# The last stage of a decoder block with merged elementwise operations, normalisations on ScalarE and a one-input scaling on GpSimd

## The edit

The probabilities get eight buffers in place of four. The two score banks become one tile of two banks; the row maximum and the reciprocal of the row sum each take two units in one instruction. Square, cube, tanh and GELU work on 1024 columns in place of 512, and the maximum of the GELU on all 2048. The two layer normalisations go from VectorE (subtract, multiply) to ScalarE (scale and bias), for which VectorE computes -mean/std per row. GpSimd's scaling changes from a product with a broadcast second tensor to a product with a scalar per partition. Each engine's list has a new order; two units of the first product move to the next period. The diff, cut to its core (ScalarE's new list is left out; the old lists stand in the kernel above):

```diff
--- before.py
+++ after.py
@@ -1387,12 +1387,12 @@
             nmax, esum, rsum = (tb(n, [P, UN]) for n in ("nmax", "esum", "rsum"))
-            Pb = tb("Pb", [P, 4, 512])
+            Pb = tb("Pb", [P, UN, 512])
...
             am2, amc2, rec2, qs2, inv2 = (tb(n, [P, 1]) for n in ("am2", "amc2", "rec2", "qs2", "inv2"))
-            amp = tb("amp", [P, NB])
+            shift1, shift2 = tb("shift1", [P, 1]), tb("shift2", [P, 1])
...
-            pS = [tbank("pS0"), tbank("pS1")]
+            pS = ts.enter_context(nc.psum_tensor("pS", [P, 2, 512], F32))
...
+            def halves(m):
+                return slice(m * 1024, (m + 1) * 1024)
...
             def period(p):
+                    nxt, cur, b, c, d = tile(p, -1), tile(p, 0), tile(p, 1), tile(p, 2), tile(p, 3)
+                    if c is not None:
+                        product1(c, 2)
+                    if cur is not None:
+                        scores(cur, 1)
+                    if c is not None:
+                        product1(c, 3)
+                    if b is not None:
+                        values(b)
+                    if cur is not None:
+                        probabilities(cur, 0)
+                    if d is not None:
+                        hq_by_channel(d, 0)
+                    if cur is not None:
+                        scores(cur, 2)
+                    if d is not None:
+                        hq_by_channel(d, 1)
+                    if cur is not None:
+                        probabilities(cur, 1)
+                        probabilities(cur, 2)
+                        scores(cur, 3)
+                        probabilities(cur, 3)
+                    if d is not None:
+                        product2(d, 0)
+                    if cur is not None:
+                        probabilities(cur, 4)
+                    if d is not None:
+                        product2(d, 1)
+                    if cur is not None:
+                        ctx_by_key(cur)
+                    if b is not None:
+                        xq_by_channel(b)
+                    if cur is not None:
+                        probabilities(cur, 5)
+                    if nxt is not None:
+                        scores(nxt, 0)
+                    if b is not None:
+                        product1(b, 0)
+                    if cur is not None:
+                        probabilities(cur, 6)
+                    if b is not None:
+                        product1(b, 1)
+                    if cur is not None:
+                        probabilities(cur, 7)
...
-                    at(act, "T_full", t, UN, u - 3)
-                    act.activation(Pb[:, u % 4, :], pS[u % 2][:, :], ACT.Exp, bias=nmax[:, u:u + 1],
+                    at(act, "T_full", t, UN, u + 1 - UN)
+                    act.activation(Pb[:, u, :], pS[:, u % 2, :], ACT.Exp, bias=nmax[:, u:u + 1],
...
-                def squares(t, n):
-
-                    at(act, "h", t, NB, n + 1)
-                    if n == 0:
+                def squares(t, m):
+
+                    at(act, "h", t, NB, 2 * m + 2)
+                    if m == 0:
                         at(act, "hq", t, 1, 0)
-                    act.activation(hh[:, cols(n)], h[:, cols(n)], ACT.Square, scale=float(np.sqrt(0.044715)))\
+                    act.activation(hh[:, halves(m)], h[:, halves(m)], ACT.Square, scale=float(np.sqrt(0.044715)))\
                         .then_inc(sem("hsq"), 1)
 
-                def tanhs(t, n):
-                    at(act, "hcube", t, NB, n + 1)
-                    act.activation(hh[:, cols(n)], hh[:, cols(n)], ACT.Tanh, scale=GELU_C).then_inc(sem("htanh"), 1)
+                def tanhs(t, m):
+                    at(act, "hcube", t, 2, m + 1)
+                    act.activation(hh[:, halves(m)], hh[:, halves(m)], ACT.Tanh, scale=GELU_C).then_inc(sem("htanh"), 1)
+
+                def norm(t, rs, sh, dst, n, done):
+                    at(act, "shift" + n, t, 1, 1)
+                    act.activation(dst[:, :], row(xacc, t), ACT.Identity, bias=sh[:, 0:1], scale=rs[:, 0:1])\
+                        .then_inc(sem(done), 1)
+
+                def queries(t):
+                    at(act, "S_full", t, UN, 0)
+                    norm(t, rstd1, shift1, qn, "1", "qn")
+
+                def rows_normalised(t):
+                    at(act, "roundedxq", t, 1, 0)
+                    norm(t, rstd2, shift2, xn, "2", "xn")
...
-                    at(pool, "rsum", t, UN, u + 1)
-                    pool.tensor_tensor(Pb[:, u % 4, :], Pb[:, u % 4, :], rsum[:, u:u + 1].to_broadcast([P, 512]),
-                                       ALU.mult).then_inc(sem("Pn"), 1)
+                    wait_apart(pool, sem("mhalf"), 1, sem("rsum"), t * UN + (u + 1))
+                    pool.tensor_scalar(Pb[:, u, :], Pb[:, u, :], rsum[:, u:u + 1], None, ALU.mult).then_inc(sem("Pn"), 1)
...
+                    nxt, cur, b, d = tile(p, -1), tile(p, 0), tile(p, 1), tile(p, 3)
+                    if cur is not None:
+                        normalise(cur, 0)
+                    if nxt is not None:
+                        rstd(nxt, ve1, rstd1, "1")
+                    if cur is not None:
+                        normalise(cur, 1)
+                        normalise(cur, 2)
+                    if b is not None:
+                        rstd(b, ve2, rstd2, "2")
+                    if cur is not None:
+                        normalise(cur, 3)
+                        normalise(cur, 4)
+                        normalise(cur, 5)
+                        normalise(cur, 6)
+                    if d is not None:
+                        result(d)
+                    if cur is not None:
+                        normalise(cur, 7)
...
-                def norm(t, mv, rs, dst, n, done):
+                def shift(t, mv, rs, dst, n):
+
                     at(dve, "rstd" + n, t, 1, 1)
-                    dve.tensor_scalar(dst[:, :], row(xacc, t), mv[:, 0:1], rs[:, 0:1], ALU.subtract, ALU.mult)\
-                        .then_inc(sem(done), 1)
-
-                def queries(t):
-                    at(dve, "S_full", t, UN, 0)
-                    norm(t, mv1, rstd1, qn, "1", "qn")
-
-                def maximum(t, u):
-                    at(dve, "S_full", t, UN, u + 1)
-                    dve.tensor_reduce(nmax[:, u:u + 1], pS[u % 2][:, :], AX.X, ALU.max, negate=True)\
-                        .then_inc(sem("nmax"), 1)
-
-                def sum_inverse(t, u):
-                    at(dve, "P", t, UN, u + 1)
-                    dve.reciprocal(rsum[:, u:u + 1], esum[:, u:u + 1]).then_inc(sem("rsum"), 1)
+                    dve.scalar_tensor_tensor(dst[:, :], mv[:, 0:1], -1.0, rs[:, 0:1], ALU.mult, ALU.mult)\
+                        .then_inc(sem("shift" + n), 1)
+
+                def maximum(t, j):
+                    at(dve, "S_full", t, UN, 2 * j + 2)
+                    dve.tensor_reduce(nmax[:, 2 * j:2 * j + 2], pS[:, :, :], AX.X, ALU.max, negate=True)\
+                        .then_inc(sem("nmax"), 2)
+
+                def sum_inverse(t, j):
+                    at(dve, "P", t, UN, 2 * j + 2)
+                    dve.reciprocal(rsum[:, 2 * j:2 * j + 2], esum[:, 2 * j:2 * j + 2]).then_inc(sem("rsum"), 2)
...
-                def cube(t, n):
-
-                    at(dve, "hsq", t, NB, n + 1)
-                    dve.scalar_tensor_tensor(hh[:, cols(n)], hh[:, cols(n)], 1.0, h[:, cols(n)], ALU.add, ALU.mult)\
+                def cube(t, m):
+
+                    at(dve, "hsq", t, 2, m + 1)
+                    dve.scalar_tensor_tensor(hh[:, halves(m)], hh[:, halves(m)], 1.0, h[:, halves(m)], ALU.add, ALU.mult)\
                         .then_inc(sem("hcube"), 1)
 
-                def gelu(t, n):
-
-                    at(dve, "htanh", t, NB, n + 1)
-                    dve.scalar_tensor_tensor(h[:, cols(n)], hh[:, cols(n)], 1.0, h[:, cols(n)], ALU.add, ALU.mult)\
+                def gelu(t, m):
+
+                    at(dve, "htanh", t, 2, m + 1)
+                    dve.scalar_tensor_tensor(h[:, halves(m)], hh[:, halves(m)], 1.0, h[:, halves(m)], ALU.add, ALU.mult)\
                         .then_inc(sem("gelu"), 1)
 
-                def gelu_max(t, n):
-                    at(dve, "gelu", t, NB, n + 1)
-                    dve.tensor_reduce(amp[:, n:n + 1], h[:, cols(n)], AX.X, ALU.max, apply_absolute_value=True)\
-                        .then_inc(sem("amp"), 1)
+                def gelu_max(t):
+                    at(dve, "gelu", t, 2, 2)
+                    dve.tensor_reduce(am2[:, :], h[:, :], AX.X, ALU.max, apply_absolute_value=True)\
+                        .then_inc(sem("amhq"), 1)
...
+                    nxt, cur, b, c, d = tile(p, -1), tile(p, 0), tile(p, 1), tile(p, 2), tile(p, 3)
+                    if nxt is not None:
+                        statistics(nxt, st1, mv1, ve1, "1", 64.0)
+                    if c is not None:
+                        hidden(c, 1)
+                        hidden(c, 2)
```

(142 more changed lines are left out.)

## The computation

```python
x = x + delta_net(layernorm(x), ...)
x = x + xattn(layernorm(x), ctx, ctx)
x = x + ffn(layernorm(x), w1, w2)

def xattn(q, k, v):              # 8 heads; the 256..512 tokens and channels regrouped by reshape
    qk = einsum('bdm,bdn->bmn', qh, kh) * scale
    return einsum('bmn,bcn->bcm', softmax(qk), vh)

def ffn(x, w1, w2):              # 512 -> 2048 -> 512
    return bitlinear(new_gelu(bitlinear(x, w1)), w2)

def bitlinear(x, w):             # rows of x rounded to 8 bits by their maximum, w to -1, 0, 1
    return einsum('bsd,hd->bsh', activation_quant(x), w_q) * scale
# new_gelu(x) = 0.5 x (1 + tanh(c (x + 0.044715 x^3)))
```

## Baseline

| | |
|---|---|
| time, median of 3 runs | 3684.01 us (3678.67 to 3690.62) |
| the profiled execution's own time | 3685.38 us |
| its span | 3683.6 us |
| busy over the span: TensorE, VectorE, ScalarE, GpSimd | 93%, 61%, 47%, 48% |
| the five last slices of 40 (92.1 us each): TensorE, VectorE, in tenths | 77776, 88887 |

### Its profile

One profiled execution on the slowest core, in us unless ns is written; L12 is line 12 of the kernel. 1 busy time (PEld: TensorE's weight loads), 2 busy tenths in 40 slices (PEclk: granted clock), 3 DMA queues, 4 the chain that ended last, 5 costly groups with the idle time before them and its releaser, 6 DMA issues. The chain is left out here.

```text
span 3683.6 us, 63704 instructions
## 1 busy us (share of the span) xinstructions
PE 3429.0 (93%) x19816; PEld 2046.2 (56%) x19846; DVE 2236.5 (61%) x3984; ACT 1744.3 (47%) x4467; POOL 1755.0 (48%) x3100
## 2 busy tenths in 40 slices
PE   5899999999999999999999999999999999677776
PEld 4465566555556565656665666565655566233333
DVE  3555555665555555556556666555655555488887
ACT  2344444444444444444444444444444444365554
POOL 0455555555555555545555555555555554233332
PEclk9999999999999999999999999999999999788887
DMA  3211111112111111112111111121111110400000
GB/s 125 81 52 52 52 52 52 52 42 78 47 52 52 52 52 52 52 61 70 44 46 47 52 52 52 63 75 52 52 52 53 52 52 17 155 16 9 9 9 15
DMA packets 112328, 193.49 MB, mean 53 GB/s; under 512 B 54384, under 2 KB 54512, under 8 KB 101872
## 3 DMA queue, kind: packets, MB, share of 16 engines
q1 hardware_dynamic: 111984, 189.21, 15.2%
HBM read 172.39 MB, written 16.79 MB: 51 GB/s over the span
## 5 line engine op out<-in xcount | busy, mean ns | idle before, releaser
L502 PE MATMUL A<-xt,wqkv_sb 128*128 128x512 f32 x2048 | 993.8, 629 | 10.7 <-DMA cw<-in_convw 9.0
L1014 DVE SCALAR_TENSOR_TENSOR cv<-A,cw,cv 128x511 f32<-128x511 f32 (+2 forms) x768 | 574.0, 747 | 444.4 <-ACT cv L790 426.2
L502 PEld LDWEIGHTS A<-xt,wqkv_sb 128*128 128x128 f32 x2048 | 404.1, 203 | 443.9 <-issue 435.1
L1252 POOL TENSOR_TENSOR gle<-con,cur 128x512 f32<-128x512 f32 x128 | 135.1, 1077 | 1030.0 <-PE A L513 1030.0
L577 PE MATMUL A<-wout_sb,yT 128*128 128x512 f32 x1024 | 463.8, 596 | 11.1 <-ACT yT L858 11.1
L553 PE MATMUL A<-wz_sb,xt 128*128 128x512 f32 x1024 | 458.6, 596 | 14.3 <-DVE cv L1014 7.8
L1279 POOL TENSOR_TENSOR Xs<-Xs,Xd 128x126 f32<-128x126 f32 (+22 forms) x992 | 391.9, 395 | 77.7
L1276 POOL TENSOR_TENSOR Xd<-As,Xs 128x126 f32<-128x126 f32 (+22 forms) x992 | 383.3, 386 | 78.9 <-DVE As L1070 8.2
L804 ACT ACTIVATE th<-cv 128x512 f32<-128x512 f32 x256 | 161.7, 632 | 433.6 <-DVE cv L1014 433.6
L790 ACT ACTIVATE cv<-A,cw 128x512 f32<-128x512 f32 x256 | 175.5, 685 | 366.0 <-PE A L502 348.1
L553 PEld LDWEIGHTS A<-wz_sb,xt 128*128 128x128 f32 x1024 | 191.6, 191 | 250.2 <-issue 250.2
(11 more groups left out here) (183 smaller groups left out, 6416.3 us busy)
## 6 DMA issues: line engine op xcount, KB each, us to landing
wqkv_sb<-in_wqkv SPq DMA_DIRECT2D x64, 1024.0 KB, 6.5
wz_sb<-in_wz SPq DMA_DIRECT2D x32, 1024.0 KB, 7.3
wout_sb<-in_wout SPq DMA_DIRECT2D x32, 1024.0 KB, 6.1
wn<-in_wffn SPq DMA_DIRECT2D x32, 320.0 KB, 3.3
a_x<-in_x SPq DMA_DIRECT2D x4, 1024.0 KB, 5.4
xT_scratch<-xts SPq DMA_DIRECT2D x4, 1024.0 KB, 3.9
xt<-xT_scratch SPq DMA_DIRECT2D x4, 1024.0 KB, 4.9
b_xacc<-in_x SPq DMA_DIRECT2D x4, 1024.0 KB, 5.4
```

Source lines behind the costliest of these rows:

```text
L502: last = pe.matmul(slot(kind, m)[:, :], wqkv_sb[:, k, n * P:(n + 1) * P], xt[:, k, :], start=(k == 0), stop=(k == HC - 1))
L1014: ins = dve.scalar_tensor_tensor(o, slot(kind, m)[:, 0:T - j], cw[:, par, n, TAPS - 1 - j:TAPS - j], o, ALU.mult, ALU.add)
L1252: pool.tensor_tensor(gle[:, c % 2, :, :], le, per_head(cur[:, par, GLOG, c, :]), ALU.mult)\
```

## Forecast, written ahead of the run

VectorE's list was taken to bound the last stage: 2.5 us less work and 0.7 less waiting cut its 30.73 us period by 3.2 to about 27.5; over 15 full periods 48 us, giving 3636 us, 80% range 3614 to 3662.

## Measured

Faster: a run takes 1.4% less time than it did.

| | before | after |
|---|---|---|
| time, median | 3687.03 us (4 runs) | 3634.38 us (3631.79 to 3635.43, 4 runs) |
| ratio to before | 1 | 0.9859, 95% interval 0.984 to 0.9879 |
| span of the profiled execution | 3683.6 us | 3633.3 us |
| first to last residual addition, 15 periods | 449.0 us | 399.7 us |

The kernel became faster by 52.7 us. In the two traces the stretch between the first and the last of VectorE's 16 residual additions accounts for 49.3 of the 50.3 us of span.

What follows compares the result with a forecast made beforehand.

Steps and rivals of the forecast that it cites:

- VectorE's list sets the period: Last stage: VectorE, fullest at 25.64 of 30 us, with fixed order and some 4.4 us of waits, sets the 30.73 us period.
- Moving the normalisations: Last stage: two normalisations leave VectorE for ScalarE, two shifts of about 0.3 us come back; 1.4 us net a period.
- Merging: VectorE, last stage: a dozen fewer large instructions and four fewer reciprocals, fixed part about 0.22 us each, give about 1.2 us.
- The way to a slower kernel: Last stage: merged maximum puts scores, maximum, exponentials in series four times a period; about 31.5 us, 3700 us; slower: chance 0.06.
- GpSimd's scaling: Last stage: with one tensor input, 0.6 to 0.9 us instead of 1.04, shortening only the latency to the transposes.
- Collisions with the quantisation: Last stage: GpSimd colliding with the quantisation may cost some of the gain; no size given.
- Less waiting: VectorE, last stage: the new order and eight probability buffers remove a little waiting, counted as 0.7 us a period.

## Looking back

### Why the prediction was right, and where it was wrong

The forecast was 3636 us; the kernel took 3634.38, from 3687.03. Range, direction and period (27.5 forecast, 27.26 measured) held, but the premise was too simple, the gain from merging was not there, and the total came out so close because errors cancelled.

**The main cause** is the new order of the lists together with a lighter VectorE list; neither brought much alone. The stretch from the first to the last of VectorE's residual additions, 15 periods, took 449.0 us before and 399.7 us after. With the new order and the eight probability buffers kept, and the two normalisations, the two-input scaling and the 512-column pieces put back, it took 449.8 us, and the kernel 3677.95 us against 3684.81 before the change. With the normalisations alone moved to ScalarE in the old order the kernel took 3693.42 us against 3683.29, nothing gained. In the new order, putting back the normalisations alone cost 22.3 us of the stretch, the two-input scaling alone 18.3, the pieces alone 4.0: 44.6 of the 50.1 that putting back all three cost. Not tried were the merges and the one-input scaling in the old order, and the order without the extra buffers.

**VectorE's list sets the period: half right.** It was the fullest engine, but the old period had two paths of nearly one length: VectorE's list, and GpSimd's scaling, TensorE and ScalarE's copies from the reciprocals to the next scores, with TensorE at 1.2 GHz after a gap of 4.39 us. The granted clock, 0.83 before and 1.00 after, was no term of the sum. Idle matmuls in TensorE's waits, with nothing else changed, held it at 1.00 and brought the old period from 30.73 to 29.28 us, and the kernel from 3684.68 to 3666.06. How much of the change's own 3.47 us a period is the clock isn't shown: putting back the normalisations, or the two-input product, cost some of the clock too (0.88 to 0.94 in many periods). With the two-input product put back VectorE worked 25.6 us in every inner period, but those at full clock took 27.75 us and those where it fell 29.3 to 30.0.

**Moving the normalisations, 1.4 us a period net: the size was about right, its way into the period not.** In the old order VectorE's work fell by 1.45 us and the period stayed at 30.73 us, as the wait for the next scores grew by as much. In the new order, putting them back made the period 28.88 us on average, 1.6 more, and the kernel 3655.89 us; but only 1.0 us of this was VectorE's work, as both normalisations took 0.54 us there, and 0.6 us were waits.

**Merging, 1.2 us a period: wrong.** With all merged operations cut up again the period was 27.28 us for 27.26 and the kernel took 3632.97 us. The forecast took the fixed part of about 0.22 us from single instructions and left only some of it hidden; back to back nearly all is (four GELU pieces 2.68 us, two halves 2.62), and what VectorE worked more (0.75 us) fell into a wait for TensorE. The Trainium skill ("VectorE: DVE Perf Modes", the section on the TRN2 errata) gives a float32 tensor_tensor as (N+151)/0.96 ns, 691 ns at 512 columns. The trace agrees for one instruction, 692 ns at the median for the residual addition, which has one input in PSUM; for a run of them the measured start-to-start distance decides.

**The way to a slower kernel, a merged maximum that holds scores, maxima and exponentials in series: it did not come.** With the maxima, and the other merged operations, cut up the period was as long. (The period of 31.5 us given for it would make some 3696 us by the same 15 periods, not 3700.)

**GpSimd's scaling, 0.6 to 0.9 us and no matter for the end: wrong on both counts.** It took 1.57 us at the median and 1.86 on average, where the two-input product took 1.04. Yet with the product put back the kernel took 3643.19 us: VectorE's entries became 1.29 us a period longer, as both engines worked at once, and the period 0.5 us longer at full clock and 2.0 to 2.7 us longer where the clock fell.

**Collisions with the quantisation "may cost some": right, and sized.** Its two 2048-column passes took 2.10 and 1.55 us on average for 1.29 and 1.23, 1.1 us a period. VectorE's work fell by 2.05 us with these 1.1 us in it, where 2.5 were forecast.

**Less waiting, 0.7 us: right in direction, too small.** VectorE's idle time fell from 4.36 to 2.94 us a period. Work that fell by 0.45 us less than forecast and waits that fell by 0.7 us more partly cancelled, which is why the total came out so close; that is luck.

### What to carry to other kernels

Before adding up what leaves the fullest engine, look for the second path that runs beside it: here 1.45 us of VectorE's work left and the period stayed at 30.73 us. A wait of TensorE can cost twice, once by its length and once by the half-speed stretch behind it: here, after 4.39 us, scores took 2.08 us for 1.13. Judge an operation on GpSimd by what VectorE's instructions take while it runs, and a merge by the distance of starts in a run, not by the length of one instruction.

### What the runs showed of the hardware that was not expected

- GpSimd and VectorE hold each other up, and in these rows the one that starts second is the longer: with the two-input product put back, a cube took 2.02 us for 1.22 when GpSimd's product had started 0.10 us ahead of it, and GpSimd's product 1.98 us for 1.04 when the cube was first. The Trainium skill ("GPSIMD Engine Reference", 1. Specifications) names contention with VectorE's instructions that have two SBUF inputs or run in a two-port mode; the trace agrees for the cube, which has two SBUF inputs. The float32 quantisation, with one, was longer too (2.14 us for 1.29); in which mode it runs no run here shows.
- GpSimd's product with a scalar per partition took 1567 ns (median) for 128x512 float32, the one with a broadcast tensor 1041 ns. The Trainium skill (the same page, 4.1 Engine selection) calls one-input operations roughly line-rate; this form was 1.5 times as long as the two-input one, and the measurement decides.
- In the old order, 14 filling matmuls a period held TensorE's clock at 1.00 in some periods of one execution; in others its mean was 0.89, and they took 30.75 us against 29.29, with the same instructions.
